# Attention one head at a time, and the FFN projection in four quarters with the next quarter's quantization between the tiles

## The edit

In attention one head is done at a time. Score banks, exponential buffers and transposed weights alternate by the tile's parity, three dummy matmuls (512 columns, into a bank that nobody reads) are recorded behind each step's scores, the pipeline is not drained between heads, and K and V of the next head are built behind tile 8 of the present one.

The FFN projection has four quarters of 512 output columns instead of two halves of 1024. The two weight buffers alternate by quarter. Only the first quarter's 16 chunks are quantized ahead of the matmuls; the others are cut into thunks, 7 of which are recorded behind each token tile of the quarter before. h is therefore read four times; a tile's load is split into halves, one issued by SyncE and one by GpSimd, which also issues the store of the tile's result. A tile now has one group of 64 matmuls. In the last quarter `fin_tile` follows: its x1 load is issued by GpSimd and its output store by SyncE, the other way round than before. The quantization uses `ovl2` as scratch, as `ovl1` holds the second h buffer and the results.

```diff
-        def quant_thunks(src_f32_ap, src_key, dst_bf_ap, dst_key):
+        def quant_thunks_g(src_f32_ap, src_key, dst_bf_ap, dst_key,
+                           QA, QSG, QM):
             th = []
-            th.append(lambda: p.op("S", (lambda a=src_f32_ap: lambda s: s.copy(qa, a))(),
+            th.append(lambda: p.op("S", (lambda a=src_f32_ap: lambda s: s.copy(QA, a))(),
                                    reads=[src_key], writes=["q_a"]))
             th.append(lambda: p.op("V", lambda v: v.tensor_reduce(
-                qred, qa[:].rearrange("p (g s) -> p g s", s=64), axis=AX.X,
+                qred, QA.rearrange("p (g s) -> p g s", s=64), axis=AX.X,
                 op=ALU.add, apply_absolute_value=True),
                 reads=["q_a"], writes=["q_red"]))
...
+        def quant_thunks(src_f32_ap, src_key, dst_bf_ap, dst_key):
+            return quant_thunks_g(src_f32_ap, src_key, dst_bf_ap, dst_key,
+                                  qa[:], qsg[:], qm[:])
...
-            kst5 = rsc[:, 256:1280]
+            kst5 = wbfs(2)
...
+                for tt in range(NT):
+                    kc = ctok[:, tt * 32 + h:tt * 32 + h + 1]
+                    p.op("V", (lambda tt=tt, kc=kc: lambda v: v.tensor_scalar(
+                        kst5[:, tt * 128:(tt + 1) * 128],
+                        rkp[:, tt * 128:(tt + 1) * 128],
+                        kc, None, ALU.mult))(),
+                        reads=[("rkp", tt), "ctok"], writes=[("kst", tt)])
+                pairs = [(kst5[:, tt * 128:(tt + 1) * 128], ("kst", tt),
+                          khTp(hp)[:, tt * 128:(tt + 1) * 128], ("khT", hp, tt))
+                         for tt in range(NT)]
+                transpose_batch(pairs, id_bf[:], "id_bf")
...
-            def p5_base(h, i):
-                if i <= 7:
-                    return 1024 * (h % 2)
-                return 0
-
-            def pslot(h, i):
-                return 2 * (h % 2) + (i % 2)
-
-            def pT_ap(h, i, width):
-                basec = 4096 if h % 2 == 0 else 10240
-                if i <= 7:
-                    return ovl1[:, basec + 1024 * (i % 2):basec + 1024 * (i % 2) + width]
-                return ovl1[:, basec:basec + width]
+            def p5_base(i):
+                return 1024 * (i % 2) if i <= 7 else 0
...
-                sl = pslot(h, i)
-                base = p5_base(h, i)
+                ip = i % 2
+                base = p5_base(i)
                 if i <= 7:
-                    mcol = 12 + 2 * (h % 2)
+                    mcol = 12 + 2 * ip
                 else:
-                    mcol = 12 + 4 * (h % 2)
-                mxi = cols[:, 0 + sl:1 + sl]
-                bsi = cols[:, 36 + sl:37 + sl]
+                    mcol = 12
+                mxi = cols[:, 0 + ip:1 + ip]
+                bsi = cols[:, 18 + ip:19 + ip]
...
+                pairs = [(wbfs(ip)[:, mb * 128:(mb + 1) * 128], ("wbf", ip),
+                          pTp(ip)[:, mb * 128:(mb + 1) * 128], ("pT", ip, mb))
                          for mb in range(i + 1)]
...
             k_build(0)
-            k_build(1)
-            pend5 = []
-            for hq in range(H // 2):
-                h0, h1 = 2 * hq, 2 * hq + 1
+            pend5 = None
+            for h in range(H):
                 for i in range(NT):
-                    for hx in (h0, h1):
-                        info = p5_mainT(hx, i)
-                        p5_mainV(hx, i, *info)
-                        if pend5:
-                            p5_partA(*pend5[0])
-                            p5_partB(*pend5.pop(0))
-                        p5_mainS(hx, i)
-                        pend5.append((hx, i))
-                while pend5:
-                    p5_partA(*pend5[0])
-                    p5_partB(*pend5.pop(0))
-                if h1 + 2 < H:
-                    k_build(h1 + 1)
-                    k_build(h1 + 2)
+                    info = p5_mainT(h, i)
+                    dummy_mm(3)
+                    p5_mainV(h, i, *info)
+                    if pend5 is not None:
+                        p5_partA(*pend5)
+                        p5_partB(*pend5)
+                    p5_mainS(h, i)
+                    pend5 = (h, i)
+                    if i == 8 and h + 1 < H:
+                        k_build(h + 1)
+            p5_partA(*pend5)
+            p5_partB(*pend5)
...
-            for dh in range(2):
-                p.barrier()
-                for db in range(8):
+            qa2 = ovl2[:, 0:2048]
+            qsg2 = ovl2[:, 2048:4096]
+            qm2 = ovl2[:, 4096:6144]
+            ystg_f = ovl1[:, 8192:12288].bitcast(F32)
+            ysl = lambda par: ystg_f[:, par * 512:(par + 1) * 512]
+            finsq = ovl2[:, 0:2048]
+            finln = ovl2[:, 2048:4096]
+
+            def wq_thunks(q):
+                X = wptq(q % 2)
+                th = []
+                for db2 in range(4):
                     for hs in range(4):
-                        par = (db * 4 + hs) % 2
-                        p.op("Y", (lambda dh=dh, db=db, hs=hs, par=par:
-                                   lambda q: q.dma_start(
+                        par = (db2 * 4 + hs) % 2
+                        th.append((lambda q=q, db2=db2, hs=hs, par=par:
+                                   p.op("Y", (lambda q=q, db2=db2, hs=hs, par=par:
+                                              lambda qe: qe.dma_start(
                                        out=xslot(par),
-                                       in_=wp_h[dh * 1024 + db * 128:
-                                                dh * 1024 + (db + 1) * 128,
+                                       in_=wp_h[q * 512 + db2 * 128:
+                                                q * 512 + (db2 + 1) * 128,
                                                 hs * 2048:(hs + 1) * 2048]))(),
-                            writes=[("wpf", par), ("xsl", par)], dma=True)
-                        quant_chunk(xslot(par), ("xsl", par), qm, "q_hat")
-                        dummy_mm(4)
-                        X = wptq(0) if db < 4 else wptq(1)
-                        xk = "wptqA" if db < 4 else "wptqB"
+                                       writes=[("wpf", par), ("xsl", par)],
+                                       dma=True)))
+                        th += quant_thunks_g(xslot(par), ("xsl", par),
+                                             qm2, "q_hat", qa2, qsg2, qm2)
                         pairs = []
                         for k in range(16):
                             hb = hs * 16 + k
-                            dst = X[:, hb * 512 + (db % 4) * 128:
-                                    hb * 512 + (db % 4) * 128 + 128]
-                            pairs.append((qm[:, k * 128:(k + 1) * 128], "q_hat",
-                                          dst, (xk, hb)))
-                        transpose_batch(pairs, id_bf[:], "id_bf")
-                wA = [("wptqA", hb) for hb in range(64)]
-                wB = [("wptqB", hb) for hb in range(64)]
-                ht_keys_o = ["q_a", "q_sg", "q_m", "q_hat", ("gT", 0)]
-                finsq = ovl1[:, 8192:10240]
-                finln = ovl1[:, 10240:12288]
-
-                def fin_tile(gt):
-                    bf, tf = gt // NT, gt % NT
-                    p.op("Y", (lambda bf=bf, tf=tf: lambda q: q.dma_start(
-                        out=xslot(0), in_=ffn_scr[bf, tf]))(),
-                        reads=[("fw", gt, 0), ("fw", gt, 1)],
-                        writes=["ffs", ("xsl", 0)], dma=True)
-                    p.op("Y", (lambda bf=bf, tf=tf: lambda q: q.dma_start(
-                        out=xslot(1), in_=x1_scr[bf, tf]))(),
-                        writes=["x1s", ("xsl", 1)], dma=True)
-                    ln_cols("ffs", xslot(0), E, finsq, ["finsq"], LN_EPS)
-                    ln_apply(["finln"], finln, "ffs", xslot(0))
-                    p.op("V", lambda v: v.tensor_add(xslot(1), xslot(1), finln),
-                         reads=["x1s", "finln"], writes=["x1s", ("xsl", 1)])
-                    k = ("ow", gt)
-                    p.op("G", (lambda bf=bf, tf=tf: lambda q: q.dma_start(
-                        out=out_h[bf, tf], in_=xslot(1)))(),
-                        reads=["x1s"], writes=[k], dma=True)
-                    out_keys.append(k)
-
+                            dst = X[:, hb * 512 + db2 * 128:
+                                    hb * 512 + db2 * 128 + 128]
+                            pairs.append((qm2[:, k * 128:(k + 1) * 128], "q_hat",
+                                          dst, ("wpt", q % 2, hb)))
+                        th += transpose_thunks(pairs, id_bf[:], "id_bf")
+                return th
+
+            def fin_tile(gt):
+                bf, tf = gt // NT, gt % NT
+                p.op("Y", (lambda bf=bf, tf=tf: lambda q: q.dma_start(
+                    out=xslot(0), in_=ffn_scr[bf, tf]))(),
+                    reads=[("fw", gt, q4) for q4 in range(4)],
```

(154 more changed lines are left out.)

17 lines of the change are left out of this document (8 added, 9 removed).

## The program it belongs to

```python
def attn(x, Wq, Wkv, Wkvh, Wg, Wout):           # x: [b, 2048, 2048], 16 heads of 128
    q = (x @ Wq.T).reshape(b, n, H, D)
    kv = x @ Wkv.T; kv_head = x @ Wkvh.T; g = x @ Wg.T
    log_f = concatenate([zeros, log_sigmoid(g)], axis=1)
    kv_head = cumsum(kv_head * exp(cumsum(log_f, axis=1)[:, :-1]), axis=1)
    k = einsum('bnd,bnh->bnhd', kv[..., :D], kv_head[..., :H])   # one K and V for all heads,
    v = einsum('bnd,bnh->bnhd', kv[..., D:], kv_head[..., H:])   # scaled per token and head
    q, k = rope(q), rope(k)
    p = softmax(causal(einsum('bnhd,bmhd->bhnm', q, k) / sqrt(D)))
    return einsum('bhnm,bmhd->bnhd', p, v).reshape(b, n, H * D) @ Wout.T

def ffn(x, w_gate_up, w_proj):                  # [16384, 2048], [2048, 8192]
    gate, up = split(x @ ternary_quant(w_gate_up).T)   # groups of 64: sign or 0, times a scale
    h = rms_norm(silu(gate) * up)
    return h @ ternary_quant(w_proj).T

x = x + layernorm(attn(layernorm(x)))
x = x + layernorm(ffn(layernorm(x)))
```

## Where the time went without the edit

| | |
|---|---|
| time before, median of 2 runs | 13662.01 us (13647.35 to 13676.66) |
| the profiled execution | 13579.94 us, span of its slowest core 13578.3 us |
| spans of the 8 cores | 13421.6 to 13578.3 us |
| TensorE matmul busy | 9433.5 us (69%) |
| VectorE busy | 5634.6 us (41%) |
| ScalarE busy | 3038.3 us (22%) |
| chain that ended last | TensorE 64%, VectorE 24%, issue 7%, DMA 2% |

### Profiler output for the unedited kernel

One profiled execution on the slowest core, in us unless ns is written; L12 is line 12 of the kernel. 1 busy time (PEld: TensorE's weight loads), 2 busy tenths in 40 slices (PEclk: granted clock), 3 DMA queues, 4 the chain that ended last, 5 costly groups with the idle time before them and its releaser, 6 DMA issues.

```text
span 13578.3 us, 142358 instructions; the slowest of 8 cores (13421.6 to 13578.3 us)
## 1 busy us (share of the span) xinstructions
PE 9433.5 (69%) x47742; PEld 4587.1 (34%) x47742; DVE 5634.6 (41%) x14306; ACT 3038.3 (22%) x3981; POOL 254.1 (2%) x292
## 2 busy tenths in 40 slices
PE   5555455475555445468888888888888729972998
PEld 2223233232223333233444444444343314431443
DVE  4455555534455555433333333333333370027111
ACT  2012111142011112142222222222222340014111
POOL 0000000000000000000000000000000000000000
PEclk7875555587775555589999999999888859985998
DMA  2000000142000000151111111111111123332575
GB/s 83 17 10 1 1 1 1 48 137 70 25 2 1 1 1 1 56 180 42 45 44 46 44 46 44 46 42 44 42 42 42 49 78 92 93 89 76 164 204 170
DMA packets 259606, 753.23 MB, mean 55 GB/s; under 512 B 20944, under 2 KB 156240, under 8 KB 205648
## 3 DMA queue, kind: packets, MB, share of 16 engines
q1 hardware_dynamic: 217424, 559.55, 13.6%
q0 software_dynamic: 41472, 184.57, 4.5%
HBM read 559.51 MB, written 184.55 MB: 55 GB/s over the span
## 4 chain that ended last, share of the span: by engine, by line
PE 64%; DVE 24%; issue 7%; DMA 2%; ACT 1%; DVEq 1%; SPq 0%; ACTq 0%; POOLq 0%
PE s_ps L962 13%; PE o_psA L962 8%; PE o_psB L962 7%; PE o_psA L1091 7%; PE o_psB L1091 7%; PE tr_ps L304 5%; DVE ovl L323 3%; PE s_ps L833 3%; DVE cols L709 3%; PE o_psA L479 3%; PE o_psB L479 3%; DVE ovl L383 2%; PE o_psA L762 2%; PE o_psB L762 2%; PE s_ps L677 2%
## 5 line engine op out<-in xcount | busy, mean ns | idle before, releaser
L304 PE MATMUL tr_ps<-id_bf,ovl 128*128 128x128 bf16 x4096 | 430.5, 269 | 1576.2 <-DVE ovl L383 594.0
L730 ACT ACTIVATE wbf<-s_ps,cols 128x640 bf16<-128x640 f32 (+15 forms) x512 | 597.8, 1168 | 2781.1 <-DVE cols L718 2781.1
L304 PE MATMUL tr_ps<-id_bf,wbf 128*128 128x128 bf16 x4864 | 623.0, 293 | 707.2 <-DVE ovl L323 503.6
L304 PEld LDWEIGHTS tr_ps<-id_bf,ovl 128*128 128x128 bf16 x4096 | 333.3, 120 | 1759.6 <-issue 1739.8
L975 DVE TENSOR_TENSOR ovl<-wf,o_psB 128x512 bf16<-128x512 f32 x256 | 176.0, 688 | 1706.0 <-PE o_psB L962 1697.6
L323 DVE COPY ovl<-tr_ps 128x1024 bf16<-128x1024 bf16 (+6 forms) x1024 | 618.2, 604 | 514.8 <-PE tr_ps L304 492.6
L304 PEld LDWEIGHTS tr_ps<-id_bf,wbf 128*128 128x128 bf16 x4864 | 475.8, 133 | 1050.4 <-issue 1046.2
L978 ACT ACTIVATE ovl<-ovl 128x512 bf16<-128x512 bf16 x512 | 322.3, 629 | 1852.2 <-DVE ovl L975 1618.2
L962 PE MATMUL s_ps<-bigA,ovl 128*128 128x512 bf16 x3072 | 697.5, 384 | 0.0
L962 PE MATMUL s_ps<-bigB,ovl 128*128 128x512 bf16 x3072 | 696.7, 384 | 0.0
L962 PE MATMUL o_psA<-bigA,ovl 128*128 128x512 bf16 x2048 | 606.2, 463 | 0.0
(11 more groups left out here) (166 smaller groups left out, 14071.3 us busy)
## 6 DMA issues: line engine op xcount, KB each, us to landing
wbf<-wgu SPq DMA_DIRECT2D x128, 1024.0 KB, 4.8
wf<-x SPq DMA_DIRECT2D x64, 1024.0 KB, 5.2
h_scr<-ovl POOLq DMA_DIRECT2D x128, 512.0 KB, 4.8
wf<-wp SPq DMA_DIRECT2D x64, 1024.0 KB, 5.7
wf<-wq SPq DMA_DIRECT2D x32, 1024.0 KB, 6.8
wf<-wout SPq DMA_DIRECT2D x32, 1024.0 KB, 6.0
x_scr<-wf POOLq DMA_DIRECT2D x32, 1024.0 KB, 4.2
ffn_scr<-ovl POOLq DMA_DIRECT2D x64, 512.0 KB, 7.0
```

Of the source, the lines that this page charges most:

```text
L304: ins = t.transpose(tr_ps[:, gi * 128:(gi + 1) * 128], sa, ident)
L730: lambda s: s.activation(wbfs(sl)[:, 0:rng], s_ps[:, base:base + rng], AF.Exp, bias=bsi, scale=SCALE, accum_out=cols[:, 40 + sl:41 + sl]))(),
```

## Measured

Change in run time: +10.6%.

| | before | after |
|---|---|---|
| median of all runs | 13667.2 us (10 runs, 13434.56 to 14204.15) | 15482.82 us (12 runs, 14903.47 to 15700.61) |
| profiled execution | 13579.94 us | 14941.0 us, span of its slowest core 14939.4 us |
| from the start to the FFN projection (first use of `inv_sb`) | 10769.9 us | 10580.2 us |
| FFN projection, from there to the end | 2808 us | 4359 us |

The kernel is slower: the ratio is 1.1056, with a 95% interval of 1.0946 to 1.1167. It is taken over the executions in which no die ran at a lower clock than the other; the medians of the table include the rest.

A forecast was written before the change was run, and what follows sets the result against it. The projection was taken as bound by TensorE, with the Pool queue's order deciding. Projection about 3900 us against 2800 (+1100), attention -200: 13660 + 1100 - 200 = 14560 us; predicted 14550 us, range 13950 to 15050.

The forecast's parts named there:

- Rivals: FFN projection: four reads of h, or quantization and transposes between groups, hold TensorE up; a tile stays at 28 us or more.
- the size of the half load: FFN projection: a half load of h takes 7 to 9 us, none hidden, so about 10.5 us of TensorE idle a group.
- The clock: FFN projection: gaps between matmul groups lower the granted clock, so a group takes 16 us, against 13.97 us before.
- The last quarter: FFN projection: SyncE's half load also waits for output store, x1 load and add; about 35 us a group, 1120 us.
- Attention: Attention: dummy matmuls mostly hide and should raise the clock, eight drains per batch go; about -200 us of 3400.
- First chunks: FFN projection: 16 weight chunks still quantized ahead of the matmuls, 220 us.
- Three quarters: FFN projection, all but the last quarter: 96 groups at 26.5 us, 2545 us.
- the other side: Half loads 5 us, clock stays up, projection 3150 us, attention gains 400: 13600 us; chances 0.10 within 2%, 0.06 faster.

## Review

### Why the prediction was right in direction and too low

The forecast was 14550 us, with a range of 13950 to 15050. The measured ratio of 1.1056 puts the changed kernel at 15104 us, 54 us above the range (its fastest run, 14903 us, lies inside). The direction and the mechanism were right; one term of the sum was too small.

**The cause was named rightly, and is shown.** The prediction said that the order of the GpSimd queue decides: the second half of the next tile's h is issued behind the store of this tile's result, which waits for this tile's last matmul, so the transfer that double buffering (loading the next tile while this one is multiplied) should hide is laid bare at every tile. With that half issued by SyncE the kernel took 13917 us instead of 14903 (fastest runs), and a tile of the first quarter 18.7 us instead of 30.0. With the x1 load and the output store back on their former queues as well it took 13371 us, about the 13527 us of the kernel before. The converse holds: the kernel before, with nothing changed but half of its h load moved to GpSimd, went from 13527 to 14511 us. The main cause of the slowdown is thus the issuing queue of three transfers, 1532 us by the fastest runs, not the restructured computation: with the queues mended the projection takes 2767 us (median of the cores), against 4329 in the changed kernel and 2732 in the kernel before.

**Rivals.** Four reads of h instead of two are no limit: in the version with all three queues put back the last quarter moved 240 GB/s, where the slow kernel had about 95 in the first three quarters and 147 in its last. Quantization between the tiles does hold TensorE up, since a transpose waits in its queue for VectorE (in the trace with the queues mended 42 times in the first three quarters, 248 us in all): there a tile took 18.7 us instead of the 14 us of bare matmuls, 96 x 4.7 = 450 us in three quarters. But it replaces 48 exposed chunks at 13.6 us, 653 us. In the slow kernel its transposes are free, as they fit under the wait for h (the two tiles with 16 transposes and no chunk in flight took 29.2 and 27.8 us, where the tiles without a chunk took 28.8 on average), but the load of a 1 MB weight chunk is not: tiles beside which one was in flight took 32.2 us on average, the others 28.8, so some 46 x 3.4 = 155 us by this estimate.

**The step that failed is the size of the half load.** The prediction took 7 to 9 us for it, an estimate from the 13.1 us of a full load, half of which is 6.6, and with it 10.5 us of idle TensorE a group. Measured were 10.1 us from issue to landing (median) in tiles with no weight chunk in flight and 13.3 us in those with one, 14.5 us of idle on average, and 30.4 us a tile instead of 26.5, so 377 us short over 96 tiles. The prediction priced the half load as if it had the DMA engines to itself. It did not: in the instant that releases GpSimd, the end of a tile's matmuls, its buffer comes free as well, so SyncE issues the half load for the tile after the next (12609.26 us), 2 us ahead of GpSimd's (12611.28 us), and in about half of the tiles a weight chunk of 1 MB is being loaded too. In the kernel before with half of its h load moved to GpSimd, the one half load that ran without SyncE's landed in 8.3 us, within the 7 to 9 us forecast, and those beside it in 10.9 to 11.8 us. So the price was right for a half load alone, and the company that it keeps was left out. The mean DMA share fits that: 0.73 at 190 GB/s while the one ran without SyncE's (12627.7 to 12636.0 us), 0.91 at 216 GB/s beside it (11710.2 to 11721.7), and in the changed kernel 0.92 at 218 GB/s (12611.3 to 12621.9), where the matmuls that followed had 0.00 to 0.02. No run of its own separates the transfers; this rests on comparing tiles within the traces. The late half took 8.3 us alone (one load), 10.1 and 11.5 us beside SyncE's half (medians in the changed kernel and in the kernel before with its half moved), and 13.3 us beside a weight chunk as well.

**The clock** was sized well: 16 us a group forecast, an estimate between 13.97 us at a granted clock of 1.00 and the 17.5 us (13.97 / 0.80) of 0.80, and 16.0 us measured on average over 96 tiles. So the whole miss of these tiles lies in the idle time, 14.5 us against 10.5. That gaps lower the clock is in the traces as well. Behind its wait of 13.10 us the group at 12622.16 starts with matmuls 0.43 us apart for 5.5 us, at a granted clock of 0.50, and goes on 0.21 us apart at 1.00. In the trace with the three queues mended a group behind a wait of 7.00 us for VectorE and 16 transposes (11539.27 us) took 16.33 us, at a granted clock of 0.50 over its first 4.8 us, and the group right behind it, with no gap ahead, 13.98 us at 1.00. So in these traces a wait cost its own length and a slower start, 2.0 us on average (16.0 - 13.98).

**The last quarter** was forecast at 35 us a tile for the chain of result store, x1 load, add and output store ahead of the h load, and took 36.2 us. When only the h half was put back on SyncE it stayed at 39.5 us, since the output store still stood ahead; with that store back on GpSimd and the x1 load on SyncE it fell to 22.4 us.

**Attention** was forecast to gain 200 us. By the medians over the cores it gained 119 us in the two stages: 65 from dropping the drains and building K and V inside the stream (measured with the dummies left out), 55 from the dummies. The clock rose from 0.54 to 0.66 only, and VectorE has 970 us of work in a stage of 1641 us, which the higher TensorE clock did not shorten: it was 965 us in the experiment without the dummies, at a clock of 0.55.

**The sum, mended.** First chunks: 220 us forecast, 227 measured. Three quarters: 2545 and 2922. Last quarter: 1120 and 1159. Attention: 200 and 124 (traced cores). What follows the last matmul, 51 us, was in no term. With these, 14560 + 7 + 377 + 39 + 76 + 51 = 15110 us, against the 15104 us that the ratio gives. That the two agree so closely is in part luck: 23 us of the sum are its roundings (1100 us for 1085, 2800 for 2808), and the two traced executions themselves differ by 1361 us, a ratio of 1.100.

**Why the other side did not come.** It wanted half loads that land in 5 us. Of the 128 that GpSimd issued in the traced core none did (the shortest took 8.3 us), and the clock didn't stay up: the granted clock was 0.77 over the first 96 tiles.

### What to carry to other kernels

In this program each engine issues its DMAs in the order of recording, and a prefetch recorded behind a store waits for what that store waits for: in GpSimd's timeline here the store waited 28.30 us for the tile's result, until 12610.56, and the half load was issued at 12611.28. When a load is split or moved to another engine "to share the work", list what stands ahead of it in that engine's order and ask of each whether it waits for the present tile; here one such item cost 11 us a tile (30.0 us against 18.7 in the first quarter), although the DMA engines were busy for little more than a third of the time (0.37 over the first 96 tiles). And once a transfer is exposed, price it with everything that the same event releases: here a half load took 8.3 us alone, and 10 to 13 us beside the others.

### What the runs showed that was not expected

- The mended kernel with four quarters carried 240 GB/s in its last quarter with a DMA share of 0.88, and its tiles took 22.4 us where 27 were expected. The last pass of the kernel before had shown 205 GB/s at a share of 0.73, and that was what it needed, not what the transfers could bear.
- The issue of a half load on GpSimd took 1.70 us of that engine (median), on SyncE 0.67 us for as many bytes in the same pattern. As the second of two on SyncE it took 3.2 to 8.1 us in the mended kernel (median 4.4), off the critical path while SyncE was a tile ahead: from 10800 to 12600 us TensorE waited 0.8 us for h.
- The mended kernel owes its 13371 us to the attention and not to the four quarters: the kernel before with the new attention alone, its dummies left out, took 13367 us with its two passes as they were.
- Three dummy matmuls a step, 768 in an attention stage, cost no time there: the traced stage is 24 us shorter with them than without, at TensorE's busy time of 1034 us against 848.
